# Router gates computed in two parts on VectorE, in a fused attention and expert kernel

**Profile.** One profiled execution on the slowest core, in us unless ns is written; L12 is line 12 of the kernel. 1 busy time (PEld: TensorE's weight loads), 2 busy tenths in 40 slices (PEclk: granted clock), 3 DMA queues, 4 the chain that ended last, 5 costly groups with the idle time before them and its releaser, 6 DMA issues. The chain is left out here.

```text
span 1476.0 us, 26805 instructions
## 1 busy us (share of the span) xinstructions
PE 1423.3 (96%) x8320; PEld 1188.8 (81%) x8320; DVE 1067.4 (72%) x3085; ACT 899.1 (61%) x2536; POOL 765.6 (52%) x915
## 2 busy tenths in 40 slices
PE   5899999999999999999999999999999999999998
PEld 4678888888888888888888888888888888888876
DVE  5667777777777777777777777777777777777763
ACT  6456566666566566566566666566566566566552
POOL 3335555445555545555545555545564545554544
PEclk8699999999999999999999999999999999999999
DMA  4001000101000001000000000000000010000000
GB/s 145 19 1 34 34 29 13 34 27 34 33 21 22 33 27 34 34 15 27 27 34 34 34 11 31 27 34 34 34 8 34 27 34 34 34 8 34 8 22 22
DMA packets 29071, 43.62 MB, mean 30 GB/s; under 512 B 4672, under 2 KB 12288, under 8 KB 28928
## 3 DMA queue, kind: packets, MB, share of 16 engines
q1 hardware_dynamic: 28928, 41.90, 8.3%
HBM read 25.11 MB, written 16.78 MB: 28 GB/s over the span
## 5 line engine op out<-in xcount | busy, mean ns | idle before, releaser
L305 PE MATMUL bkM<-we,x2T 128*128 128x512 f32 x3072 | 784.2, 398 | 1.3 <-DVE acc_v L932 1.0
L305 PEld LDWEIGHTS bkM<-we,x2T 128*128 128x128 f32 x3072 | 554.6, 188 | 127.3 <-ACT a_out L602 9.1
L602 ACT ACTIVATE a_out<-bkM,gate 128x256 f32<-128x256 f32 x512 | 215.5, 476 | 158.7 <-PE bkM L305 158.6
L446 POOL TENSOR_TENSOR a_sum<-a_sum,a_out 128x256 f32<-128x256 f32 x256 | 189.2, 739 | 84.5 <-ACT a_out L602 52.2
L932 DVE SCALAR_TENSOR_TENSOR acc_v<-bkM,gate,acc_v 128x256 f32<-128x256 f32 x384 | 185.5, 483 | 50.1 <-PE bkM L305 40.5
L402 POOL TENSOR_TENSOR rstd<-ve,minus_half 128x4 f32<-128x4 f32 x64 | 64.8, 1012 | 243.1 <-DVE ve L739 243.1
L402 POOL TENSOR_TENSOR q_r<-q_ve,minus_half 128x16 f32<-128x16 f32 x32 | 93.2, 2911 | 132.2 <-DVE q_ve L815 132.2
L433 POOL TENSOR_TENSOR probs<-probs,p_inv 128x308 f32<-128x308 f32 x128 | 91.7, 716 | 84.2 <-DVE p_inv L830 84.2
L402 POOL TENSOR_TENSOR k_r<-k_ve,minus_half 77x8 f32<-77x8 f32 x32 | 52.3, 1633 | 140.3 <-DVE k_ve L788 140.3
L513 ACT ACTIVATE xn<-x_sb,shift,rstd 128x256 f32<-128x256 f32 x128 | 66.5, 590 | 80.3 <-DVE shift L748 80.3
L451 POOL TENSOR_TENSOR y<-a_sum,acc_v 128x256 f32<-128x256 f32 x128 | 94.3, 737 | 17.3 <-issue 0.4
(11 more groups left out here) (162 smaller groups left out, 2789.4 us busy)
## 6 DMA issues: line engine op xcount, KB each, us to landing
x_sb<-in_x SPq DMA_DIRECT2D x32, 512.0 KB, 3.7
out<-y SPq DMA_DIRECT2D x64, 256.0 KB, 2.0
ctx_sb<-in_ctx SPq DMA_DIRECT2D x32, 154.0 KB
stage<-in_L_ffn_We SPq DMA_DIRECT2D x2, 1024.0 KB, 9.0
stage<-in_L_xattn_Wkv SPq DMA_DIRECT2D x1, 512.0 KB, 6.4
stage<-in_L_xattn_Wq SPq DMA_DIRECT2D x1, 256.0 KB, 6.6
stage<-in_L_xattn_Wfc SPq DMA_DIRECT2D x1, 256.0 KB, 4.1
bias_bc<-in_L_xattn_fc_b SPq DMA_DIRECT2D x1, 128.0 KB, 5.3
```

The source lines that it names most:

```text
L305: mm = nc.tensor.matmul(out, l, r, start=(i == 0), stop=(i == len(terms) - 1))
L446: nc.gpsimd.tensor_tensor(a, o[:, 0] if i == 1 else a, o[:, i], ALU.add).then_inc(a_summed.sem, 1)
L602: ins = nc.scalar.activation(a_out[:, t % 2, (e // 4) * 2 + i], bkM[1][:, i * D:(i + 1) * D], ACT.Copy, scale=gate[:, m.parity, t, e:e + 1])
```

**Old kernel.**

- time, median of 3 runs: 1478.52 us (1478.26 to 1478.87)
- the profiled execution's own time: 1477.74 us
- its span: 1476.0 us
- TensorE matmul busy: 1423.3 us (96%)
- VectorE busy: 1067.4 us (72%)
- ScalarE busy: 899.1 us (61%)
- GpSimd busy: 765.6 us (52%)
- expert products, L305 bkM<-we,x2T: 784.2 us in 3072 matmuls, 398 ns each
- granted TensorE clock: 0.984 of full speed

**Reference program.**

```python
x = x + tanh(g_xattn) * attention(layernorm(x), ctx)       # x: 64 x 256 x 256 float32
h = layernorm(x)
logits = einsum('btd,ed->bte', h, Wr)                      # 8 experts
top_vals, top_idx = top_k(logits, 2)
w = softmax(top_vals, axis=-1)
oh = one_hot(top_idx.reshape(B, T * 2), 8)
pos = (cumsum(oh, axis=1) - oh) at top_idx
keep = pos < C                                             # C = 97
out = x + tanh(g_ffn) * einsum('btk,btkd->btd', w, where(keep, h @ We[top_idx], 0))
```

**Change tried.** The function of the gates is cut in two. The six operations that need only egap and the masks are issued in slot 13, ahead of the low halves of pT of tiles 0 and 1. The two that compare the positions with the capacity stay in slot 14, ahead of the low halves of tiles 2 and 3, with the waits that belong to them. No operation is added or left out.

```diff
--- before.py
+++ after.py
@@ -906,15 +906,19 @@
                 did(nc.vector.tensor_tensor(g_part[:, 1], mask[:, 1], bc(w_top[:, 1]), ALU.mult))
                 dve.wait_ge(gate_chain.sem, gate_chain.at(p, 5))
                 did(nc.vector.tensor_tensor(g_all[:], g_part[:, 0], g_part[:, 1], ALU.add))
+
+            def kept_gates(p):
+
                 dve.wait_ge(gate_chain.sem, gate_chain.at(p, 6))
                 dve.wait_ge(pos_done.sem, pos_done.at(p))
                 dve.wait_ge(v_added.sem, v_added.before(p, 2))
                 dve.wait_ge(a_ready.sem, a_ready.before(p, 2))
                 for b in range(BP):
-                    did(nc.vector.scalar_tensor_tensor(
+                    nc.vector.scalar_tensor_tensor(
                         out=gate[:, p.parity, b * SUB:(b + 1) * SUB],
                         in0=pos_ps.rearrange("p (s b e) -> p b s e", s=SUB, b=BP)[:, b], scalar=float(CAP),
-                        in1=g_all[:, b * SUB:(b + 1) * SUB], op0=ALU.is_lt, op1=ALU.mult))
+                        in1=g_all[:, b * SUB:(b + 1) * SUB], op0=ALU.is_lt, op1=ALU.mult
+                    ).then_inc(gate_chain.sem, 1)
 
             def experts(m, c):
                 t, ep = c // (E // 2), c % (E // 2)
@@ -1009,12 +1013,15 @@
                         experts(m, k)
                     if f:
                         inverse(f, 3)
-                if k == 13 and f:
-                    pT_part(f, 0)
-                    pT_part(f, 1)
+                if k == 13:
+                    if p:
+                        gates(p)
+                    if f:
+                        pT_part(f, 0)
+                        pT_part(f, 1)
                 if k == 14:
                     if p:
-                        gates(p)
+                        kept_gates(p)
                     if f:
                         pT_part(f, 2)
                         pT_part(f, 3)
```

**Outcome.** The edit saved 1.3% of the run time.

The changed kernel takes 1460.11 us (median of 4 runs, 1459.7 to 1460.95) against 1478.69 us for the kernel before in the same comparison: ratio 0.9871, 95% interval 0.9854 to 0.9888. The forecast was 1460 us.

A forecast was written before the change was run, and what follows sets the result against it. TensorE, busy 96% of the span, was taken to bound the kernel. A net gain of 0.2 to 0.68 us a pair, likeliest 0.6, times 32 gives 19 us: 1460 us forecast, range 1455 to 1473.

The forecast's parts named there:

- this wait is TensorE's one regular stall where the change acts, so removing it shortens the pair: Ahead of the first attention product's second half: TensorE's wait for low halves of pT, 0.68 us in tile 3's case, goes.
- the six operations take 1.4 to 1.9 us in the new place: On VectorE ahead of tile 0: six gate operations beside GpSimd work, two stretched to 0.63 us, 1.4 to 1.9 us together.
- the first product starts 0 to 0.5 us later: On TensorE: tile 1 ends at 745.1 to 745.6 instead of 744.65, so the first attention product starts 0 to 0.5 us later.
- The sum: Over a whole pair: net gain 0.2 to 0.68 us, likeliest 0.6; times 32 that is 19 us.
- The reason given: On VectorE: the gate chain between tiles 1 and 2 delays tile 3; six operations moved earlier fill 0.97 us of idleness.
- The way to be slower: Ahead of tile 0: GpSimd holds the six operations 2.5 us or more, 0.3 us a pair lost, 1488 us; slower 0.05.

**Why the prediction was right.**

The main cause: VectorE makes the low halves of pT, the transposed probabilities, tile by tile. Before the change it did the eight gate operations between those of tiles 1 and 2, and TensorE's second attention product waited for the low half of tile 3. That wait was 21.2 us in 32 waits; with the change it is 0.7 us in 2, and the time falls from 1478.69 to 1460.11 us. Times within a pair are counted here from the start of TensorE's product of the positions, which repeats every 44.46 us before and every 43.88 us with the change.

Point by point:

- The step "this wait is TensorE's one regular stall where the change acts, so removing it shortens the pair" held. The low half of tile 3 ends 4.77 us behind the positions in place of 6.07, and the distance between the starts of the two products fell from 2.92 to 2.16 us.
- The step "the six operations take 1.4 to 1.9 us in the new place" held with 1.85 us. GpSimd held them nearly as much as before, only in part others of them: the product of the weight and egap went from 0.626 to 0.495 us, one multiplication of a mask by a weight went from 0.191 to 0.707 us (median), and the sum of the two parts from 0.633 to 0.193 us. So the gain isn't one of shorter operations.
- The step "the first product starts 0 to 0.5 us later" held with 0.27 us: it now waits for the low half of tile 1, delayed by the six operations. This is the price of the change. With the two operations on the positions put ahead of tile 0 as well, the kernel took 1469.24 us: they delayed the first product by 0.28 us more, and the pair by as much.
- The sum was 0.2 to 0.68 us a pair, likeliest 0.6. The traces show 44.46 - 43.88 = 0.58 us, which over 32 pairs is 18.6 us, as measured: 0.76 us won between the starts of the first and second product, 0.27 us lost ahead of the first, and 0.09 us won behind the start of the second, since the third product follows it after 0.69 us (739.53 to 740.22 in the timeline after) in place of 0.78. The forecast had neither the 0.09 us nor the whole of the 0.76 us: it won back the stall alone, 0.68 us, and took off the delay of the first product. With the measured delay that gives 0.41 us, 1465 us; that 0.6 us, which needs a delay under 0.1 us, came out so close is in part luck. The third product before the change, behind the second at 748.16:

```profile
748.94 1.53 PE L305 MATMUL bkC<-pT,vz 77*128 77x256 f32 x12
```

- The reason given was in part too narrow. It named the place of the chain, between tiles 1 and 2, but also told the gain as six operations that fill 0.97 us of idle VectorE time. With the whole chain moved the other way, behind tile 3, VectorE idles 0.94 us there again and the kernel is as fast, 1459.58 us. What counts is that the chain doesn't delay tile 3, which TensorE waits for. The idle time is what keeps the price of the early place small: with 1.85 us of work ahead of it, tile 0 starts only 0.73 us later (2.14 us behind the positions in place of 1.41), and of that 0.44 us go into the slack between the end of tile 1's low half and the first product, which was 0.59 us and is 0.15 us.
- The way to be slower was named rightly, but without the clock. Six operations that GpSimd holds for 2.5 us or more were put at 0.3 us a pair, 1488 us. With six more small operations behind them, 1.85 and 1.53 us of work ahead of tile 0, the kernel took 1548.82 us, 88.7 us more than with the change. The first product then starts 1.51 us later than with the change, some 48 us in all, and the rest, some 40 us, is the clock: in 18 of 30 pairs the granted clock fell to half for a few us after TensorE's stall of 1.62 us. The stalls of 0.68 us of the kernel before left it at 1.00 in the steady stretches.

That GpSimd holds some small VectorE operations is seen in this trace: while GpSimd's addition runs from 735.00 to 735.75, the VectorE multiplication that starts at 735.10 ends at 735.81. The Trainium skill, page "SBUF — State Buffer", section "Who interferes with whom", says that a VectorE instruction with two inputs in SBUF contends with a GpSimd instruction that reads SBUF, and that one blocks until the other has ended. This case agrees: the multiplication takes 0.71 us and ends 0.06 us behind GpSimd's, while the reciprocal with its single input took 0.18 us in all 32 pairs of the kernel before. But two inputs are not a condition for being held in this kernel: the six small operations added in a test have one input in SBUF each, and two of the six took 0.71 and 0.70 us, each to just behind the end of a GpSimd addition.

The clock's fall after a stall of 1.62 us is in the records: the granted clock, 1.00 up to the end of the stall at 736.46, is 0.50 of full speed in the 2.6 us that the next expert product takes. The Trainium skill, page "TensorE: Matmul & The Clock Gate", section "What's actually happening", says that the engine has two levels, 1.2 and 2.4 GHz, and falls to the lower when it was idle. The granted clock of 0.50 agrees with the two levels, and the six matmuls of 1.53 us that took 2.74 us agree with a stretch at the lower one. That the idleness brings the fall fits these runs, in which each of 18 falls comes 0.6 to 1.8 us after a stall of 1.6 us, but 9 stalls of the same length were followed by a clock of 1.00, so the length of one stall alone doesn't decide it.

What stays open: whether a part of the six operations ahead of tile 0 and the rest between the tiles would save the remaining 0.27 us. It wasn't tried. It is also open why the clock falls after some of the stalls of 1.62 us and not after others.

**What to carry to other kernels.**

Where TensorE waits for the last of several equal pieces of VectorE work, look at what else VectorE does ahead of that piece, and move what nobody needs yet out of its way, to either side. Then price the new place by the next wait: work ahead of an earlier piece costs what exceeds the idle time and the slack there, and work behind the last piece costs what exceeds the slack of whatever waits for that work. Count small operations beside a busy GpSimd at their length in that neighbourhood, not at their shortest.

**What the runs showed of the hardware.**

- Six independent 128x4 operations on VectorE, one input in SBUF each, took 1.25 us between tiles 1 and 2 and 1.53 us ahead of tile 0, where 0.66 us had been expected from a spacing of 0.11 us. In each place two of the six were held beside GpSimd (0.39 to 0.749 us each); the medians were 0.155 and 0.157 us.
- TensorE stalls of 1.61 to 1.66 us, one a pair of some 45 us, were followed in 18 of 27 cases by a few us at half the full clock, at a cost of 1.6 to 3.4 us a pair. Stalls of 0.38 and 0.68 us had no such effect.
